# Four expansion buffers, a ring of 14 groups and a lag of three in the last edge pass of a graph network

## The diff under test

In mode "mlp" the ring of gathered rows holds 14 groups for 8, the destination windows have six buffers for four, ST and `pre` four for two, `pn` three for two. TensorE expands three groups ahead for one, VectorE makes ST four groups ahead for two, and the add of a group comes three groups later for two. The 8 ring semaphores stay: `flight` gives one to each pair of groups, seven pairs in all, and a wait for one group of a pair is then a wait for both. Mode "sum" keeps its ring of 8 and its two banks; its add lags one group as before, and its semaphores are as before.

```diff
@@ -453,7 +453,9 @@
 def edge_light(nc, sb, mode, table, acc, c, d):
 
     mlp = mode == "mlp"
-    NR, NS, ND, NW = RING, 4, 4, 2
+    NR, NS, NP2, ND, NT4, NW = (14, 4, 3, 6, 4, 2) if mlp else (8, 4, 2, 4, 4, 2)
+    LATE = 3 if mlp else 1
+    PW = 2 if mlp else 1
     PE, DVE, SP = mybir.EngineType.PE, mybir.EngineType.DVE, mybir.EngineType.SP
     NQ = NB // 4
 
@@ -474,14 +476,14 @@
         S = s("S", [P, NS, 4, P])
         zb = s("zb", [P, 512], BF16)
         iop = ps("iop", [P, 3, P])
-        pn = [ps(f"pn{i}", [P, 512]) for i in range(2)]
+        pn = [ps(f"pn{i}", [P, 512]) for i in range(NP2)]
         if mlp:
             lrb = s("lrb", [P, NW, EB], U8)
             w = s("w", [P, B, NB])
             crowb = s("crowb", [P, F])
             dw = s("dw", [P, ND, 4, F])
-            ST = s("ST", [P, 2, 4, P])
-            pre = [ps(f"pre{i}", [P, 4, P]) for i in range(2)]
+            ST = s("ST", [P, NT4, 4, P])
+            pre = [ps(f"pre{i}", [P, 4, P]) for i in range(NT4)]
             s_base = sem("s_base")
             s_edge = [sem(f"s_edge{i}") for i in range(NW)]
             s_dw = [sem(f"s_dw{i}") for i in range(ND)]
@@ -517,8 +519,11 @@
                 e.dma_start(frow[q][p + i:p + i + 1, k % DEEP, :].bitcast(U8), byte[:, bass.ds(r0[i], F * 4)]
                             ).then_inc(s_far[q][k % DEEP], 16)
 
+        def flight(g):
+            return g // PW % (NR // PW)
+
         def gathered(g):
-            return s_g[g % NR], landed[g % NR] + 16 * sum(near(k) for k in range(g % NR, g + 1, NR))
+            return s_g[flight(g)], landed[flight(g)] + 16 * sum(near(k) for k in range(min(GR, g // PW * PW + PW)) if flight(k) == flight(g))
 
         def windows(g):
             return s_dw[g % ND], 16 * sum(SIZE[k] for k in range(g % ND, g + 1, ND))
@@ -580,7 +585,7 @@
                         continue
                     e.indirect_dma_start(rows[:, g % NR, j, :], None, table,
                                          bass.IndirectOffsetOnAxis(ap=idx[:, b, t:t + 1].bitcast(I32), axis=0)
-                                         ).then_inc(s_g[g % NR], 16)
+                                         ).then_inc(s_g[flight(g)], 16)
 
         if mlp:
             @block.scalar
@@ -613,18 +618,18 @@
 
                 sw, nw = windows(g)
                 e.wait_ge(sw, nw)
-                if g >= 2:
-                    e.wait_ge(s_pre, g - 1)
+                if g >= NT4:
+                    e.wait_ge(s_pre, g - NT4 + 1)
                 e.wait_ge(s_st, g + 1)
                 for j in range(SIZE[g]):
-                    last = e.matmul(pre[g % 2][:, j, :], ST[:, g % 2, j, :], dw[:, g % ND, j, :], start=True, stop=True)
+                    last = e.matmul(pre[g % NT4][:, j, :], ST[:, g % NT4, j, :], dw[:, g % ND, j, :], start=True, stop=True)
                 last.then_inc(s_ex, 1)
 
             def place(g, r0):
 
-                if g >= 2:
-                    e.wait_ge(s_add, g - 1)
-                e.matmul(pn[g % 2][:, :], zb[:, 0:P], zb[:, :], start=True, stop=False)
+                if g >= NP2:
+                    e.wait_ge(s_add, g - NP2 + 1)
+                e.matmul(pn[g % NP2][:, :], zb[:, 0:P], zb[:, :], start=True, stop=False)
                 e.wait_ge(s_S, g + 1)
                 if mlp:
                     e.wait_ge(s_gelu, g + 1)
@@ -637,17 +642,18 @@
                         n, k = lane[4 * g + j]
                         e.wait_ge(s_far[n][k % DEEP], before[n][k % DEEP] + 16 * P * (k // DEEP + 1))
                         x = frow[n][:, k % DEEP, :]
-                    last = e.matmul(pn[g % 2][:, bass.ds(r0[j], P)], x, S[:, g % NS, j, :],
+                    last = e.matmul(pn[g % NP2][:, bass.ds(r0[j], P)], x, S[:, g % NS, j, :],
                                     start=False, stop=(j == SIZE[g] - 1))
                 last.then_inc(s_mm, 1)
 
             lag = 1 if mlp else 0
             if mlp:
-                expand(0)
+                for g in range(NT4 - 1):
+                    expand(g)
             for i in range(GR + lag):
                 g = i - lag
-                if mlp and i + 1 < GR:
-                    expand(i + 1)
+                if mlp and i + NT4 - 1 < GR:
+                    expand(i + NT4 - 1)
                 if g < 0:
                     continue
                 b, q = divmod(g, NQ)
@@ -730,10 +736,10 @@
                 b, q = divmod(g, NQ)
                 if q == 0:
                     e.wait_ge(s_edge[b % NW], 16 * (b // NW + 1))
-                if g >= 2:
-                    e.wait_ge(s_ex, g - 1)
+                if g >= NT4:
+                    e.wait_ge(s_ex, g - NT4 + 1)
                 n = SIZE[g]
-                one_hot(e, ST[:, g % 2, 0:n, :].rearrange("p t e -> p (t e)"),
+                one_hot(e, ST[:, g % NT4, 0:n, :].rearrange("p t e -> p (t e)"),
                         lrb[:, b % NW, 4 * q * P:(4 * q + n) * P], c["iotap"][:, 0:1]).then_inc(s_st, 1)
 
             def hot(g):
@@ -762,14 +768,14 @@
                 e.wait_ge(s_ex, g + 1)
                 e.drain()
                 v = rows[:, g % NR, 0:SIZE[g], :]
-                e.tensor_tensor(v, v, pre[g % 2][:, 0:SIZE[g], :], ALU.add).then_inc(s_pre, 1)
+                e.tensor_tensor(v, v, pre[g % NT4][:, 0:SIZE[g], :], ALU.add).then_inc(s_pre, 1)
 
             def add(g, r0):
 
                 e.drain()
                 e.wait_ge(s_mm, g + 1)
                 w = acc[:, 1, bass.ds(r0, 4 * P)]
-                e.tensor_tensor(w, w, pn[g % 2][:, :], ALU.add).then_inc(s_add, 1)
+                e.tensor_tensor(w, w, pn[g % NP2][:, :], ALU.add).then_inc(s_add, 1)
 
             def shift(u):
 
@@ -777,21 +783,20 @@
                 v = acc[:, 0, t * P:(t + n) * P].rearrange("p (t f) -> p t f", f=F)
                 e.tensor_tensor(v, v, iop[:, 2, :].unsqueeze(1).broadcast_to([P, n, F]), ALU.add)
 
-            lag = 2 if mlp else 1
             if mlp:
-                spread(0)
-                spread(1)
+                for g in range(NT4):
+                    spread(g)
             hot(0)
-            for i in range(GR + lag):
+            for i in range(GR + LATE):
                 if i + 1 < GR:
                     hot(i + 1)
                 if mlp and i < GR:
                     finish(i)
-                if mlp and i + 2 < GR:
-                    spread(i + 2)
+                if mlp and i + NT4 < GR:
+                    spread(i + NT4)
                 if mlp and i % 15 == 8 and i // 15 < UNITS:
                     shift(i // 15)
-                g = i - lag
+                g = i - LATE
                 if g < 0:
                     continue
                 if g % 16 == 0:
@@ -803,7 +808,7 @@
     for k in range(len(FETCHED[1]) if mlp else 0):
         c["far"][k % DEEP] += 16 * P
     for g in range(GR):
-        c["landed"][g % NR] += 16 * sum(not mlp or 4 * g + j not in FETCHED[1] for j in range(SIZE[g]))
+        c["landed"][flight(g)] += 16 * sum(not mlp or 4 * g + j not in FETCHED[1] for j in range(SIZE[g]))
 
 
 CHAIN = ("score", "scoreT", "scan1", "row1", "scanI", "col1", "scan2", "row2", "scanJ", "col2", "scan3", "exp",
```

## The program it belongs to

```python
def _L3_gnn_ref(hidden, edge_index, edge_weight, We1, be1, We2, be2, Wu1, bu1, Wu2, bu2, gamma, beta):
    src, dst = (edge_index[0], edge_index[1])
    edge_inputs = jnp.concatenate([hidden[src], hidden[dst], edge_weight[:, None]], axis=1)
    h = jax.nn.gelu(edge_inputs @ We1 + be1, approximate=False)
    messages = h @ We2 + be2
    aggregated = jax.ops.segment_sum(messages, dst, num_segments=hidden.shape[0])
    ...
```

## Where the time went without the edit

| | us |
|---|---|
| time, median of 3 runs | 10231.43 (10231.16 to 10233.38) |
| profiled execution, its own time | 10211.71 |
| its span | 10209.9 |
| gathers of the third pass, first to last start | 5325.3 to 7548.3 |
| gathers of the fourth pass, first to last start | 7687.5 to 9989.3 |
| GpSimd busy in the span | 6163.1 (60%) |
| VectorE busy | 5156.1 (51%) |
| TensorE busy | 5170.2 (51%) |

### One profiled run, no edit

How to read it: one execution, slowest core, us unless ns; L and a number is a source line. 1 busy time by engine, 2 the same in 40 slices (tenths; PEclk the granted TensorE clock), 3 DMA queues, 4 the chain that set the end, 5 groups by cost and what they waited for, 6 DMA issues and landing times. The chain is left out here.

```text
span 10209.9 us, 117807 instructions
## 1 busy us (share of the span) xinstructions
PE 5170.2 (51%) x26943; PEld 4430.9 (43%) x27385; DVE 5156.1 (51%) x11737; ACT 2353.6 (23%) x7991; POOL 6163.1 (60%) x6684
## 2 busy tenths in 40 slices
PE   1544444446355666656673332333345656666655
PEld 1433433435354555545552222222245555555553
DVE  4644544546466666666652222222244555555556
ACT  1212211224244444444460000000021111111114
POOL 5666666662556655566616666666656666666664
PEclk9566566657677777777785655565676676666677
DMA  4222222222444444444421111111123333333331
GB/s 110 45 46 46 46 46 47 47 46 86 99 99 101 101 98 98 98 99 101 99 66 46 47 46 47 46 47 46 47 62 109 100 100 102 101 101 101 99 102 43
DMA packets 869663, 769.76 MB, mean 75 GB/s; under 512 B 385028, under 2 KB 727929, under 8 KB 868606
## 3 DMA queue, kind: packets, MB, share of 16 engines
q0 software_dynamic: 230416, 528.66, 20.3%
q1 hardware_dynamic: 626235, 228.48, 9.4%
q10 hardware_dynamic: 12344, 5.06, 0.2%
HBM read 707.24 MB, written 54.30 MB: 75 GB/s over the span
## 5 line engine op out<-in xcount | busy, mean ns | idle before, releaser
L1007 POOL DMA_INDIRECT rows_h<-t_d,idx x1563 | 1483.4, 949 | 1011.3 <-issue 397.1
L581 POOL DMA_INDIRECT rows_sum<-t_d,idx x1563 | 1475.6, 944 | 962.8 <-issue 449.5
L581 POOL DMA_INDIRECT rows_mlp<-t_d,idx x1548 | 1469.7, 949 | 834.0 <-remote 419.7
L1007 POOL DMA_INDIRECT rows<-t_d,idx x1477 | 1397.9, 946 | 812.9 <-issue 399.2
L1152 PEld LDWEIGHTS pn_h<-S_h,rows_h 128*128 128x128 f32 x6252 | 1080.1, 257 | 278.8 <-issue 245.3
L1152 PE MATMUL pn_h<-S_h,rows_h 128*128 128x128 f32 x6252 | 1126.5, 345 | 143.9 <-issue 113.5
L1047 ACT ACTIVATE rows_h<-rows_h,wc_h 128x64 f32<-128x64 f32 x4688 | 1138.2, 333 | 25.1 <-issue 14.5
L772 DVE TENSOR_TENSOR big<-big,pn_sum 128x512 f32 x391 | 269.2, 688 | 1692.9 <-remote 1588.9
L620 PE MATMUL pre_mlp<-dw_mlp,ST_mlp 128*128 128x128 f32 x3126 | 681.0, 381 | 442.7 <-issue 169.4
L640 PE MATMUL pn_sum<-S_sum,rows_sum 128*128 128x128 f32 x3126 | 610.3, 360 | 528.5 <-DVE big L772 309.2
L620 PEld LDWEIGHTS pre_mlp<-dw_mlp,ST_mlp 128*128 128x128 f32 x3126 | 596.8, 282 | 496.8 <-issue 474.7
(11 more groups left out here) (361 smaller groups left out, 8611.9 us busy)
## 6 DMA issues: line engine op xcount, KB each, us to landing
dw_mlp<-bd_d SPq DMA_DIRECT2D x1563, 64.0 KB
frow_mlp<-t_d ACTq DMA_DIRECT2D x1920, 0.5 KB
frow_h<-t_d SPq DMA_DIRECT2D x1792, 0.5 KB
lrb_h<-lrrow_d SPq DMA_DIRECT2D x196, 128.0 KB
lrb_mlp<-lrrow_d SPq DMA_DIRECT2D x98, 256.0 KB
rows_h<-t_d,idx POOLq DMA_INDIRECT x1563
dw_h<-xp_d SPq DMA_DIRECT2D x1563, 3.0 KB
rows_sum<-t_d,idx POOLq DMA_INDIRECT x1563
```

The costliest lines, as they stand in the source:

```text
L581: e.indirect_dma_start(rows[:, g % NR, j, :], None, table, bass.IndirectOffsetOnAxis(ap=idx[:, b, t:t + 1].bitcast(I32), axis=0)).then_inc ...
L1007: e.indirect_dma_start(rows[:, g % NR, j, :], None, table, bass.IndirectOffsetOnAxis(ap=idx[:, b16, t:t + 1].bitcast(I32), axis=0)).then_i ...
```

## On the chip

Run time stayed within half a per cent, up by 0.19%.

The changed kernel took 10242.80 us (median of 32 runs, 10215.38 to 10275.62), the kernel before 10223.33 us on the same chips (32 runs). The ratio is 1.0019, interval 1.0012 to 1.0026: 19.5 us slower, where 60 us faster was forecast. The profiled execution after took 10200.55 us and its span was 10198.6 us.

A forecast was written before the change was run, and what follows sets the result against it. The prediction took the fourth pass's row gathers, limited by a gather queue at about 1.42 us each, as the bound; of at most 101 us it counted 60 us gained, for 10,170 us, between 9,930 and 10,240 us.

The forecast's parts named there:

- The floor of 1.245 us a gather: Fourth pass: 949 ns of GpSimd plus about 0.30 us of issue per gather; 1548 gathers need at least 1927 us.
- the 2302 us of the pass: Fourth pass: the time over which the 1548 row gathers are spread before the change, 1.488 us each.
- the 419.7 us of waiting: Fourth pass: GpSimd's wait for something remote, about 2.2 us after every eight gathers, nearly the pass's excess over its floor.
- a gather queue that lands tiles no faster than about 1.42 us each: Fourth pass: claimed limit on gathers however many are asked for, read from the third pass's 1.423 us a gather.
- like stops in the first pass: Sign for the queue limit: with a ring of 32 groups GpSimd stops for 2.83 us in the same way.
- The gain of 60 us: Fourth pass: saving counted on, below the bound because loads of destination-table windows may keep part of the rate away.
- a bound of 101 us: Fourth pass: most the change could gain, (1.488 - 1.423) us x 1548 gathers, against the third pass's rate.
- ring and chain hold the gathers: Fourth pass: ring of 8 groups, held up by the chain, causes the waits; up to 375 us go, towards 9,860 us; one in four.
- The way to end slower: Fourth pass: paired semaphores and queueing from prefetch keep 1.488 us or make it 1% worse, about 10,255 us; slower 0.12.

## Looking back

### Why the prediction was wrong

**What holds the pass, and why nothing was gained.** None of the buffers that the change enlarged was what the fourth pass lacked, nor does it wait for gathers that land late. With the buffers that it has, it is held by what GpSimd's own stream of gathers does to TensorE. While gathers are issued back to back (one per 1.25 us), others learn late that TensorE has finished: at GpSimd's stops in the kernel before, the signal of a group's placement came 8.7 us (median) behind the recorded end of its matmuls, and 10.2 us in the changed kernel, against 0.01 to 0.02 us once no gathers were issued. The signals of VectorE and ScalarE came after 0.01 us in the same stretches. VectorE and GpSimd both wait for this signal, and TensorE waits for VectorE, so the delay is in every round of the chain of one-hot, expansion, gelu, placement and add.

When gathers have gone out without a stop for long enough (15 us in one burst), TensorE itself advances only one instruction per 1.40 us or so, and a group needs 17 matmuls and 17 weight loads. The chain then nearly stands still, and comes free only once GpSimd has been silent for a few us; GpSimd is silent only when its ring is full. So the two settle in a balance: eight gathers, then GpSimd waiting over 2 us for the signal of a placement that is recorded as over some 9 us before. A larger ring is full as well: GpSimd was 6 groups ahead and is 12, and the balance is the same, 1.488 us a gather before and 1.487 after.

The number that shows the main cause is that of a kernel whose gathers went to a tile of their own, so that GpSimd never waited for the chain. It took 11320.47 us instead of 10207.75. Over 500 us TensorE did 174 matmuls while gathers were issued and 2235 once they were over. GpSimd's stops looked like the loss; they are what lets the pass's other work go on.

**Why it was slower at all.** The time from the first gather to the last placing matmul went from 2322.1 to 2341.1 us. At the start GpSimd fills 14 groups without a stop, the signal of the first placement comes 40.0 us late instead of 27.5, and GpSimd's first stop ends 79.1 us into the pass instead of 45.4. From group 10 to group 376 the chain is then 31 to 34 us behind the kernel before, at the same pace. At the end it wins 14 us back: six more groups are left behind the last gather, where one takes about 3.7 us instead of 5.9. With the ring alone put back to 8 groups, one semaphore each, and the rest of the change kept, the first stop ended after 45.7 us and the kernel took 0.9995 of the time before (0.9982 to 1.0007).

**Point by point.**

- The floor of 1.245 us a gather and the 2302 us of the pass: the spacing between stops is 1.249 us, as read. The difference to the floor is 2302 - 1927 = 375 us and not quite the 419.7 us of waiting, because each of the 192 stops holds the 0.30 us of issue that the floor has counted already. But it is no floor that the enlarged buffers could bring within reach, as the gathers at that spacing stop the chain.
- That GpSimd's waits come from a gather queue that lands tiles no faster than about 1.42 us each: this is the step that failed. The figure came from the third pass, which lacks the expansion, and from like stops in the first pass with its ring of 32 groups. The likeness was real, but what the passes share was named wrongly. With GpSimd not coupled to the chain the same gathers went out at 1.386 us with 49.7 us of waits for landings in all, and in two kernels in which GpSimd also had to wait until the group two (or three) before had landed, that wait took 10.9 us of the pass (or nothing). What ended GpSimd's waits was TensorE's late signal. The third pass has the same lateness, 14.5 us at the median wait of the add and up to 23.1 us; all experiments were made in the fourth pass, though, and for the first only the likeness of the stops speaks.
- The gain of 60 us, taken from a bound of 101 us (the difference of 1.488 and 1.423 us): it came to nothing. The bound compared two passes, and nothing showed that the change acts on their difference. The one part of it that was measured, the loads of the destination's windows, is 28.6 us, and the change keeps those loads.
- The one in four for "ring and chain hold the gathers": half of it was right. The chain does hold them, since GpSimd waits for placements. What was wrong is that more buffers would then remove the wait. More buffers of the kinds that were enlarged didn't, because TensorE gets slower the longer GpSimd issues without a stop. With one stop for seven groups the kernel took 1.0598 times as long (1.0574 to 1.0621), with a stop of 17.8 us behind 28 gathers. The four buffers of S, the one-hot matrix of the placement, were never enlarged, and VectorE now waits there (842.2 us); this chance is thus not refuted for them.
- The way to end slower was "the rate stays at 1.488", with 10,255 us: the rate did stay, and the time was 10,243. But the reason given, that an even group waits for its neighbour and that prefetch adds queueing, was not the one, as it would cost time all through the pass: the cost is made at its start, and the end gives part of it back. No run has the ring of 14 without the paired semaphores, so what the pairing adds at the start isn't told apart. A sum over the two ends was missing from the prediction, and rows for an estimate were there: six more groups in flight, each worth 5.9 us of pass (2302 / 391), are 35 us, and the start did cost 31 to 34 us before the end gave 14 back.
- TensorE's clock, not spoken of: the granted clock was 0.66 before and 0.72 after in the same stretch, and the time didn't follow: what the matmuls saved (311 to 295 us in 500) was idle time again.

**What stays open.** By what way GpSimd's issuing reaches TensorE wasn't found. It isn't TensorE alone that is touched: in the uncoupled kernel one issue of a window load by SyncE took 0.70 us (median) while gathers were issued and 0.33 us behind them, and the gathers' own records got longer, most often until a TensorE instruction started. It isn't the data alone: in that kernel the gathers' last packet ended 2.6 us behind the start of the last gather, and TensorE went on in steps for another 24 us. Nor does it start at once: in the kernel with bursts of 28 gathers the stepping began 15 us into the burst and ended some 5 us behind it. A pile of unsent signals that fills and empties would look like this; that is a guess. Why eight gathers and 2 us are the balance was not derived from these.

Two rivals weren't tried. One is more buffers for S, where VectorE now waits: they might carry the chain over 10 us of lateness, or only make GpSimd stop less and the lateness grow. The other is gathers spaced just over 1.4 us apart, which might leave TensorE free; clears of 0.15 us vanished in GpSimd's gap, and a drain made the spacing 3.36 us (ratio 1.2905, 1.2883 to 1.2926), with no steps and no lateness but gathers far too slow.

### What to carry to other kernels

A deeper ring helps only when it is sometimes empty: count how many groups the producer is ahead of the consumer. If it is always the whole ring, look for what holds the consumer; here six more slots made the fill 34 us longer, and the end gave 14 us back. Where a wait ends with "remote" in a kernel of one core, take the recorded end of the instruction that should have released it, and see how late the signal was, once while the producer runs and once while it is silent. Before calling the producer's wait the loss, let it run free in one experiment and see what that does to the other engines; here it cost 11% of the kernel. A rate that two stages share is no limit of a queue until a run has let the queue go without its consumer.

### What the runs showed of the hardware

- While indirect gathers of 128 rows are issued back to back from GpSimd (1.25 us apart), TensorE's signals to others come late: by 8.7 us (median of 192 stops) and up to 27.5 us in the kernel before, by 14.5 us (median of 196 waits) in its third pass. Without gathers, or with gathers 3.36 us apart, they come 0.01 to 0.02 us behind the recorded end. VectorE's and ScalarE's come after 0.01 us in all these stretches.
- Where such gathers go on without a stop, TensorE itself slows to one instruction per 1.40 us: 174 to 176 matmuls per 500 us, against 2235 in the same kernel when GpSimd was silent. The Trainium skill, page "SBUF — State Buffer", section "Who interferes with whom", has the port pair shared by VectorE and GpSimd as the only place of contention, none for TensorE and none between a DMA and an engine. That is said of SBUF's ports, and nothing here shows that the way leads through one; but TensorE was held back, and here the measurement decides.
- The effect lags: 15 us from the start of a burst to the first step, and 24 us from the end of the gathers' data to the last step where the stream had lasted 2.1 ms (some 5 us behind the last gather where the burst had lasted 35 us).
- It goes both ways: with TensorE in steps, gathers' records of 1.0 to 1.3 us (0.945 us otherwise) ended within 0.03 us of the start of a TensorE instruction in 394 of 498 cases.
- A drain on GpSimd behind an indirect gather waits some 2.2 us beyond the gather's record of 0.95 us; a small clear behind it costs nothing, as it fits into the 0.30 us between two gathers.
